# Edge sums kept feature-major in seven PSUM banks, with vector products summed in PSUM

## What was changed

In `stage_sums` the product is turned round: the messages are the weights, 128 features at a time, and the indicator matrix streams through, so that a bank holds four blocks of 128 features x 128 nodes. One of the eight banks now holds the vector products and their sum over three components, made by one `tensor_reduce` in place of two additions. The bank tables are taken modulo 7 by four small instructions in the first pass. The last pair of tiles, which holds no edges, is left out. In `stage_gnn` the transposes and ScalarE's copy of them go, and the mean squares move from VectorE to ScalarE.

```diff
-        k.GP, k.CH, k.TILES, k.RW, k.BANKS = GP, CH, TILES, D + 8, 8
+        k.GP, k.CH, k.TILES, k.RW, k.BANKS = GP, CH, TILES, D + 8, 7
...
+                    link(nc.vector.tensor_scalar(turns[:, :, :], bin_n[:, 0:3, :], 37.0, None, ALU.mult))
+                    link(nc.vector.tensor_scalar(turns[:, :, :], turns[:, :, :], 8, None, ALU.arith_shift_right))
+                    link(nc.vector.tensor_scalar(turns[:, :, :], turns[:, :, :], -7.0, None, ALU.mult))
+                    link(nc.vector.tensor_tensor(bin_n[:, 0:3, :], bin_n[:, 0:3, :], turns[:, :, :], ALU.add))
...
-        ev = sb("ev", [P, 2, 2, 3, MUL])
...
+        pE = c.enter_context(nc.psum_tensor("s_pE", [P, CNT], F32))
+        ev = pE[:, 0:2 * 3 * MUL].rearrange("p (t d u) -> p t d u", t=2, d=3)
+        evs = pE[:, 2 * 3 * MUL:CNT].rearrange("p (t u) -> p t u", t=2)
...
-                    nc.vector.tensor_tensor(ev[:, par], evd, shd, ALU.mult).then_inc(ev_ready.sem, 1)
                     nc.vector.tensor_tensor(mix[:, :, 0::8, :], wab, es.unsqueeze(2).to_broadcast([P, 2, 2, MUL]), ALU.mult).then_inc(te_ready.sem, 1)
+                    wait(dve, evs_ready, n - 1)
+                    nc.vector.tensor_tensor(ev, evd, shd, ALU.mult).then_inc(ev_ready.sem, 1)
+                    nc.vector.tensor_tensor(m_[:, :, 1:4, 1, :], evd, wd[:, :, MUL:P].unsqueeze(2).to_broadcast([P, 2, 3, MUL]), ALU.mult)
                     wait(dve, ev_ready, n)
-                    nc.vector.tensor_tensor(ev[:, par, :, 0, :], ev[:, par, :, 0, :], ev[:, par, :, 1, :], ALU.add).then_inc(ev2_ready.sem, 1)
-                    nc.vector.tensor_tensor(m_[:, :, 1:4, 1, :], evd, wd[:, :, MUL:P].unsqueeze(2).to_broadcast([P, 2, 3, MUL]), ALU.mult)
-                    wait(dve, ev2_ready, n)
-                    nc.vector.tensor_tensor(ev[:, par, :, 0, :], ev[:, par, :, 0, :], ev[:, par, :, 2, :], ALU.add).then_inc(ev3_ready.sem, 1)
+                    wait(dve, msg_ready, n - 1)
+                    nc.vector.tensor_reduce(out=evs, in_=ev.rearrange("p t d u -> p t u d"), op=ALU.add, axis=AX).then_inc(evs_ready.sem, 1)
                     wait(dve, te_ready, n)
                     nc.vector.tensor_tensor(m_[:, :, 1:4, 0, :], mix[:, :, 8:9, :].to_broadcast([P, 2, 3, MUL]), shd, ALU.mult)
-                    wait(dve, ev3_ready, n)
-                    nc.vector.tensor_tensor(m_[:, :, 0, 1, :], wd[:, :, 3 * MUL:D], ev[:, par, :, 0, :], ALU.mult).then_inc(msg_ready.sem, 1)
+                    wait(dve, evs_ready, n)
+                    nc.vector.tensor_tensor(m_[:, :, 0, 1, :], wd[:, :, 3 * MUL:D], evs, ALU.mult).then_inc(msg_ready.sem, 1)
...
-                            nc.tensor.matmul(pO[:, bass.ds(at[q], CNT)], eq[:, m % 4, g % 2, :],
-                                             msg[:, m % 4, g % 2, 0:8, :].rearrange("p a c -> p (a c)"),
-                                             start=False, stop=True, skip_group_check=True).then_inc(summed.sem, 1)
+                            for a in range(4):
+                                add = nc.tensor.matmul(pO[:, bass.ds(at[q] + a * P, P)], msg[:, m % 4, g % 2, 2 * a:2 * a + 2, :].rearrange("p b u -> p (b u)"),
+                                                       eq[:, m % 4, g % 2, :], start=False, stop=True, skip_group_check=True)
+                            add.then_inc(summed.sem, 1)
...
-                            for h, (a, b) in enumerate(((0, MUL), (MUL, D))):
-                                m = nc.vector.tensor_tensor_reduce(out=junk[:, v, a:b], in0=o[:, j, v, a:b], in1=o[:, j, v, a:b], scale=1.0 / (b - a),
-                                                                   scalar=0.0, op0=ALU.mult, op1=ALU.add, accum_out=ms[:, h, v:v + 1])
...
-                        nc.scalar.copy(nT[:, p].rearrange("p a b -> p (a b)"), pT[p][:, :]).then_inc(turned_ready.sem, 1)
+                        wait(act, with_sc, q * T + u)
+                        for h, (a, b) in enumerate(((0, MUL), (MUL, D))):
+                            m = nc.scalar.activation(junk[:, u, a:b], o[:, j, u, a:b], ACT.Square, scale=(b - a) ** -0.5, accum_out=ms[:, h, u:u + 1])
...
-                    for ch in range(4):
-                        m = nc.tensor.transpose(pT[p][:, ch * P:(ch + 1) * P], k.sums[:, n * CNT + ch * P:n * CNT + (ch + 1) * P], k.ident[:, :])
...
-                        m = nc.tensor.matmul(pG[p][:, ch * MUL:(ch + 1) * MUL], nT[:, p, ch, :], w2[:, min(ch, 1), :], start=True, stop=True)
+                            m = nc.tensor.matmul(pG[p][:, ch * MUL:(ch + 1) * MUL], k.sums[:, n * CNT + ch * P:n * CNT + (ch + 1) * P],
+                                                 w2[:, min(ch, 1), :], start=True, stop=True)
```

More of the change, by code:

```diff
@@ L60, in program @@
     TILES = 16 * -(-((E + NT * P) // P + 2) // 16)
+    assert (E + NT * P) // P <= TILES - 2
     assert NT == NB and NT % 2 == 1 and 0 < ELAST < GP
@@ L271, in stage_nodes @@
         tile_f, past, bin_of, bin_n = sb("tile_f", [P, 8]), sb("past", [P, 8, NT]), sb("bin_of", [P, 8]), sb("bin_n", [P, 4, 8], I32)
+        turns = sb("turns", [P, 3, 8], I32)
         petab, acttab = sb("petab", [P, 2, 8], I32), sb("acttab", [P, 2, 8], I32)
@@ L524, in places @@
                     nc.vector.tensor_scalar(fill_at[:, :, 1], ends_i[:, :], float(RW), None, ALU.mult)
+                    assert k.BANKS == 7
+                    link(nc.vector.tensor_scalar(turns[:, :, :], bin_n[:, 0:3, :], 37.0, None, ALU.mult))
+                    link(nc.vector.tensor_scalar(turns[:, :, :], turns[:, :, :], 8, None, ALU.arith_shift_right))
+                    link(nc.vector.tensor_scalar(turns[:, :, :], turns[:, :, :], -7.0, None, ALU.mult))
+                    link(nc.vector.tensor_tensor(bin_n[:, 0:3, :], bin_n[:, 0:3, :], turns[:, :, :], ALU.add))
                     def quads(h):
                         return bin_n[:, h, :].rearrange("p (a b) -> p a b", a=2)
-                    last = k.BANKS - 1
-                    for to, h, mask in ((petab[:, :, 0:4], 0, last), (petab[:, :, 4:8], 1, last), (acttab[:, :, 0:4], 2, last), (acttab[:, :, 4:8], 3, 63)):
-                        m = nc.vector.tensor_scalar(to, quads(h), mask, 9, ALU.bitwise_and, ALU.logical_shift_left)
+                    for to, h in ((petab[:, :, 0:4], 0), (petab[:, :, 4:8], 1), (acttab[:, :, 0:4], 2), (acttab[:, :, 4:8], 3)):
+                        m = nc.vector.tensor_scalar(to, quads(h), 63, 9, ALU.bitwise_and, ALU.logical_shift_left)
                     m.then_inc(tabs_ready, 1)
@@ L1009, in stage_sums @@
         apart, eq_ready = s("apart"), s("eq_ready")
-        ev_ready, te_ready, ev2_ready, ev3_ready = s("ev_ready"), s("te_ready"), s("ev2_ready"), s("ev3_ready")
+        ev_ready, te_ready, evs_ready = s("ev_ready"), s("te_ready"), s("evs_ready")
         msg_ready = s("msg_ready")
@@ L1017, in values, with n_last @@
                 skip_runtime_bounds_check_because="the table is made on the chip")[1]
+        def n_last(m):
+            return m == DUOS - 1
         def rounds(eng, body):
@@ L1056, in body @@
                         for h in range(2):
+                            if last and n_last(2 * c_ + h):
+                                continue
                             pool.wait_ge(msg_ready.sem, msg_ready.of(n * 2 + (h - YSLOTS // 2)))
@@ L1085, in later @@
                     if m < DUOS:
-                        step(i, m)
+                        if not (last and n_last(m)):
+                            step(i, m)
                     elif not last:
@@ L1100, in body @@
                         for q in range(CH):
+                            if last and c_ * CH + q == ROUND - 1:
+                                continue
                             keep(i * ROUND + (c_ * CH + q), at[q], to[q])
@@ L1113, in _ @@
             def _(dve):
-                for x in (ev_ready, te_ready, ev2_ready, ev3_ready, msg_ready):
+                for x in (ev_ready, te_ready, evs_ready, msg_ready):
                     x.credit(dve)
                 def messages(i, m):
-                    n, par = i * DUOS + m, m % 2
+                    n = i * DUOS + m
                     s0, c_, q0 = 2 * m % YSLOTS, m // 2, 2 * (m % 2)
@@ L1147, in body @@
                         for h in range(2):
-                            messages(i, 2 * c_ + h)
+                            if not (last and n_last(2 * c_ + h)):
+                                messages(i, 2 * c_ + h)
                 rounds(dve, body)
@@ L1166, in body @@
                             m, t = g // 2, i * ROUND + g
+                            if last and n_last(m):
+                                continue
                             pe.wait_ge(kept.sem, kept.of(t - (BANKS - 2)))
@@ L1392, in stage_gnn @@
         root, dn = sb("root", [P, NT]), sb("dn", [P, NT])
-        nT = sb("nT", [P, 2, 4, P])
         w2r, w2 = sb("w2r", [P, 2, MUL]), sb("w2", [P, 2, MUL])
@@ L1398, in stage_gnn @@
```

(44 more changed lines are left out.)

## The program it belongs to

```python
es, ev = ys[dst], yv[dst]                      # gathered rows: 64 scalars, 64 x 3 vectors
m0a = wA * es * sh0
m0b = wD * jnp.einsum('eud,ed->eu', ev, sh1) * INV_SQRT3
m1a = wB[:, :, None] * es[:, :, None] * sh1[:, None, :]
m1b = wC[:, :, None] * ev * sh0[:, :, None]
mid_s = jnp.concatenate([m0a, m0b], axis=1)
mid_v = jnp.concatenate([m1a, m1b], axis=1)
ns = jax.ops.segment_sum(mid_s, src, num_segments=N)
nv = jax.ops.segment_sum(mid_v, src, num_segments=N)
...                                            # ns, nv scaled by dn = rsqrt(max(degree, 1))
os_ = ns @ w2_s * inv2 + sc_s
ov = jnp.einsum('nud,uv->nvd', nv, w2_v) * inv2 + sc_v
os_ = os_ * jax.lax.rsqrt(jnp.mean(os_ * os_, axis=1, keepdims=True) + EPS) * g_s
rms_v = jax.lax.rsqrt(jnp.mean(ov * ov, axis=(1, 2))[:, None, None] + EPS)
ov = ov * rms_v * g_v[None, :, None]
```

## The kernel as it stood

| | before |
|---|---|
| median of 3 runs | 3227.85 us (3225.88 to 3306.01) |
| profiled execution, its own time | 3241.59 us |
| its span | 3239.8 us |
| TensorE busy | 2768.2 us, 85% |
| VectorE busy | 2259.6 us, 70% |
| ScalarE busy | 1864.4 us, 58% |
| GpSimd busy | 2004.5 us, 62% |
| mean granted TensorE clock | 0.932 |

### Profiler output for the unedited kernel

How to read it: one execution, slowest core, us unless ns; L and a number is a source line. 1 busy time by engine, 2 the same in 40 slices (tenths; PEclk the granted TensorE clock), 3 DMA queues, 4 the chain that set the end, 5 groups by cost and what they waited for, 6 DMA issues and landing times. The chain is left out here.

```text
span 3239.8 us, 59015 instructions
## 1 busy us (share of the span) xinstructions
PE 2768.2 (85%) x11769; PEld 1624.1 (50%) x11823; DVE 2259.6 (70%) x7510; ACT 1864.4 (58%) x4415; POOL 2004.5 (62%) x1957
## 2 busy tenths in 40 slices
PE   1997999999999999798888888888897954999997
PEld 0885555555655555333333333333333853565664
DVE  3897777777777776598888889889895963223222
ACT  6785555555555555477777777777774232222222
POOL 4564777777777777577777777777773325233222
PEclk9998999999999999899999999999999655999998
DMA  7642333333333333465656566566666142122210
GB/s 190 240 163 102 130 124 129 126 127 125 125 129 125 129 127 123 144 199 192 198 188 194 189 203 199 188 196 198 203 200 108 57 161 95 56 62 93 78 63 9
DMA packets 238289, 460.59 MB, mean 142 GB/s; under 512 B 53014, under 2 KB 152874, under 8 KB 237976
## 3 DMA queue, kind: packets, MB, share of 16 engines
q0 software_dynamic: 88240, 239.90, 22.8%
q1 hardware_dynamic: 148390, 219.08, 21.2%
q10 hardware_dynamic: 1600, 0.92, 0.1%
HBM read 291.03 MB, written 175.44 MB: 144 GB/s over the span
## 5 line engine op out<-in xcount | busy, mean ns | idle before, releaser
L1172 PE MATMUL s_pO<-s_msg,s_eq 128*128 128x512 f32 x1664 | 903.1, 625 | 159.3 <-DVE s_msg L1143 122.3
L1049 POOL DMA_INDIRECT s_y<-ysctab,s_w x832 | 874.0, 1051 | 266.1 <-issue 238.6
L785 POOL DMA_INDIRECT rec<-e_rec,e_place x784 | 758.6, 968 | 264.7 <-issue 206.1
L1094 ACT COPY sums<-s_pO x832 | 481.7, 579 | 285.6 <-PE s_pO L1172 268.5
L1172 PEld LDWEIGHTS s_pO<-s_msg,s_eq 128*128 128x128 f32 x1664 | 293.3, 193 | 555.0 <-issue 541.5
L1133 DVE TENSOR_TENSOR s_ev<-s_y,s_w 128x384 f32<-128x384 f32 x416 | 229.1, 551 | 155.4 <-DMA s_y<-ysctab,s_w 142.7
L950 PE MATMUL e_pW<-e_fc,e_h 64*128 64x256 f32 x1568 | 299.1, 461 | 2.5 <-DVE e_rec L879 2.3
L1168 PE MATMUL s_pO<-s_zero_b 128*128 128x512 bf16 x780 | 300.3, 385 | 0.0
L1075 ACT ACTIVATE s_eq<-iota,s_w 128x128 f32<-128x128 f32 x832 | 288.1, 396 | 10.0 <-DMA s_w<-rec 10.0
L878 DVE TENSOR_SCALAR e_rec<-e_pW,e_shb 128x128 f32<-128x128 f32 x392 | 135.8, 346 | 212.8 <-PE e_pW L950 211.8
L2091 PE MATMUL x_pH<-x_xT,x_w 128*128 128x489 f32 (+1 forms) x512 | 221.5, 592 | 19.4 <-ACT x_hid L1995 18.4
(11 more groups left out here) (303 smaller groups left out, 4986.0 us busy)
## 6 DMA issues: line engine op xcount, KB each, us to landing
s_w<-rec SPq DMA_DIRECT2D x208, 528.0 KB
s_y<-ysctab,s_w POOLq DMA_INDIRECT x832
ysctab<-n_ysc SPq DMA_DIRECT2D x49, 256.0 KB, 2.1
rec<-e_rec,e_place POOLq DMA_INDIRECT x784
buf<-e_zeros SPq DMA_DIRECT2D x48, 172.0 KB
x_w<-in_L_ffn_w SPq DMA_DIRECT2D x16, 512.0 KB, 5.1
x_w<-in_L_ffn_w SPq DMA_DIRECT2D x8, 1024.0 KB, 7.3
x_xb<-buf SPq DMA_DIRECT2D x8, 952.0 KB
```

Source lines behind the costliest of these rows:

```text
L785: pool.indirect_dma_start(k.rec, bass.IndirectOffsetOnAxis(ap=place[:, j, g:g + 1], axis=0), rec[:, j, g, :], None).then_inc(sent[j].sem, 16)
L1049: pool.indirect_dma_start(y[:, s_, :], None, k.ytab, bass.IndirectOffsetOnAxis(ap=w[:, c_, q, D + 1:D + 2].bitcast(I32), axis=0)).then_inc ...
L1094: nc.scalar.copy(k.sums[:, bass.ds(to, CNT)], pO[:, bass.ds(at, CNT)]).then_inc(kept.sem, 1)
L1172: nc.tensor.matmul(pO[:, bass.ds(at[q], CNT)], eq[:, m % 4, g % 2, :], msg[:, m % 4, g % 2, 0:8, :].rearrange("p a c -> p (a c)"), start=F ...
```

## Forecast, written ahead of the run

The prediction took GpSimd's gathers to bound the edge sums, and two alternating engines the closing pass. It summed 3228 + 5 (sums) - 3 (last pair) - 25 (closing pass) = 3205 us, between 3165 and 3265.

## Measured

Run time went up by 2.6%.

The changed kernel took 3320.74 us (median of 4 runs, 3318.41 to 3325.32) against 3228.2 us on the same chip. By the fast runs alone, which leave out one run of the kernel before at 3306.01 us, it took 1.0259 times as long, with a 95% interval of 1.0233 to 1.0286; the two medians divide to 1.029. It is slower by 2.6%, outside the range given.

What follows compares the result with a forecast made beforehand.

Steps and rivals of the forecast that it cites:

- the sums stage goes at GpSimd's pace: Edge sums: GpSimd's gathers set the pace, 832 of them busy 874 us and idle 266 us.
- this pace stays at 1.37 us a tile: Edge sums: GpSimd's 1.37 us for each edge tile still holds, moving the stage by -20 to +40 us.
- The term put at +5 us: Edge sums: likeliest move of the whole stage, +5 us, within -20 to +40 us.
- no gain and little loss: VectorE in the edge sums: one sum over PSUM of 384 elements, at 551 ns, replaces two additions.
- TensorE stays under GpSimd's pace with eight loads and passes: Edge sums: TensorE's eight weight loads and 128-column passes need about 1.1 to 1.2 us, under 1.37.
- The strongest way to the other side: Edge sums: TensorE's short passes reach 1.5 us a tile, adding 108 us, near 3308 us; slower by over 2%: 0.16.
- The closing pass, put at -25 us: Graph layer, 49 node tiles: 22 us off TensorE, 38 us off VectorE, 25 us of that on the path.
- The last pair left out and the bank tables, -3 us together: Edge sums: leaving out the last pair gives back 2 x 1.37 = 2.7 us; nothing put for the tables.

## Looking back

### Why the prediction was wrong

The main cause: VectorE's new message sequence delays GpSimd's gathers, which set the pace of the edge sums. A gather went from 1051 to 1163 ns, 91.1 us over the stage, because 100 of 830 gathers lasted about 2.0 us. With the old messages put back into the changed kernel it took 0.9939 times the time before; with the new messages alone in the old kernel, 1.0299 times; and with one wait moved so that VectorE stands still for about 0.13 us within its run of three products, the long gathers went altogether and the changed kernel took 0.9815 times the time before. Without the new messages the rest of the change was worth -18 us (3222.66 against 3241.0), near the -23 us forecast for the whole.

Point by point:

- That the sums stage goes at GpSimd's pace: right. After the change busy and idle time of the gathers still make the stage, (965.1 + 262.2) / 830 = 1.48 us a tile.
- That this pace stays at 1.37 us a tile, so that the stage moves by -20 to +40 us: this is the step that failed. The term put at +5 us measured +88.5 us. It took the gather's 1051 ns as a property of the gather. The trace before spoke against it: 305 of 832 gathers lasted under 960 ns and others 1.03 or 1.16 us, by what VectorE was executing when they started, and seven missed the next boundary between its instructions and lasted up to 4.6 us. The change replaced short additions in VectorE's sequence by one sum, and so left three products with two SBUF inputs running back to back. A gather that starts early in the first of them got in, in 72 of 104 cases, only when the sum began; 28 more started early in the second and got in there too. The Trainium skill says, in SBUF — State Buffer, section Who interferes with whom, that a VectorE instruction with two SBUF inputs contends with a GpSimd instruction that reads SBUF; the trace agrees for the gathers, whose row indices lie in SBUF (`s_w`): 945 ns undisturbed and 2100 ns behind three products.
- That the single sum is "no gain and little loss" on VectorE: right for VectorE's own time. The sum took 557 ns, at the 551 ns assumed, and VectorE's wait for rows grew. What counted was what the sequence did to GpSimd, which the term left out.
- That TensorE stays under GpSimd's pace with eight loads and passes: right. Eight took 0.89 us, with the clearing 1.11 us, where 1.1 to 1.2 had been put.
- The strongest way to the other side, TensorE at 1.5 us a tile and 3308 us: near in time, and wrong in mechanism. The stage did go at 1.48 us a tile, but on GpSimd.
- The closing pass, put at -25 us: right in direction, -15.4 us measured. The transposes and VectorE's squares did go, but the term was priced partly at TensorE's full clock. These are windows over TensorE's work there, before and then after; the columns are the length, busy time and count of TensorE, its weight loads, VectorE, ScalarE and GpSimd, then the granted clock, DMA share and GB/s.

```profile
2493.60:2597.00 103.40, 96.64 (x582) 93.22 (x583) 87.62 (x354) 29.84 (x56) 24.57 (x20) 0.68 0.19 60
```

```profile
2586.00:2675.00 89.00, 83.96 (x387) 82.98 (x388) 58.21 (x169) 33.08 (x195) 24.07 (x20) 0.50 0.22 69
```

Before, the granted clock was 0.68 of full, a mixture of both levels. After, it is 0.50 throughout, the 1.2 GHz level, after TensorE had stood idle 8.3 us at the start of the stage. The timeline of TensorE after:

```profile
2627.06 12.22 PE L1586 MATMUL g_pG<-g_w,sums 128*128 128x64 f32 x56 [1.25 <-DVE g_o L1512]
2640.53 12.32 PE L1586 MATMUL g_pG<-g_w,sums 128*128 128x64 f32 x56 [1.25 <-DVE g_o L1512]
```

A pass takes 12.22 / 56 = 0.218 us, where it took 0.84 / 8 = 0.105 us at full clock before. All 392 take 85 us; TensorE was busy 84 of these 89 us and VectorE 58, where it had been 97 and 88 of 103. So TensorE alone was the limit, at half speed. That the clock is the reason for the missing 10 us is read from these rows, and was not tried.

- The last pair left out and the bank tables, -3 us together with nothing for the tables: too small to see; the sums began 3.3 us later, and in the profiles of five further kernels with the same tables they began anywhere from 1333.6 to 1338.3 us, against 1334.0 us before.

What stays open: before the change VectorE also ran seven instructions with two SBUF inputs one behind the other, and there 825 of 832 gathers waited for no more than the next boundary, while seven missed it. So with short additions between the products long waits were rare, but not absent. The runs show that three full-size products in a row hold one gather in eight until the sum, and that moving one wait, so that VectorE stands still between the second and the third, ends this. They do not show how: with the wait moved, the gathers that start early in the first product got in at its end, ahead of the standstill. Nor do they show what makes the boundary to a short addition different.

### What to carry to other kernels

Where GpSimd's gathers set the pace, read their durations one by one and against VectorE's instructions: the shortest is what a gather costs, and the rest is what VectorE's sequence adds, so a change on VectorE has to be priced on GpSimd too. Taking instructions out of VectorE's stream slowed this kernel, as it joined products with two SBUF inputs into an unbroken run; a wait that makes VectorE really stand still for a tenth of a microsecond was worth 140 us here. A wait that was already met when VectorE reached it left 84 of the long gathers.

### What the runs showed of the hardware

- A gather of 945 ns was held up over three VectorE instructions, and then took 0.90 us from the start of the first one with at most one SBUF input, whether that one read PSUM (2.10 us in all) or SBUF (2.14 us). The Trainium skill, in SBUF — State Buffer, section SBUF: two separate sides, has the side that starts first hold the ports shared by VectorE and GpSimd "for the whole instruction"; here the wait went past two ends of instructions.
- In the kernel before, all seven instructions of VectorE's sequence have two SBUF inputs. Seven of 832 gathers missed the end of the instruction that they met, and all seven got in 0.20 us after the start of the last of the sequence, which is when a further one would have started, and none was ready: the next came 0.24 us or more later. Five of the seven lasted 3.9 to 4.6 us, with nine to eleven instructions starting while they stood.
- Which end a gather got in at was settled within nanoseconds: of those that started 60 to 85 ns into the first product, 72 waited for the sum and 32 got in at the end of that product, and all 72 had started 67 to 80 ns in. With VectorE standing still after the second product, all 75 with such a start got in at the end of the first, ahead of the standstill itself.
- Writing the vector products to PSUM was no loss by itself: the product took 559 ns to PSUM, and with PSUM replaced by SBUF the kernel became slower, 1.0361 against 1.0259 times the time before, each against its own runs of the kernel before.
